# One subtraction instead of two reductions to split the score maxima, in an attention stack on one core

## What was changed

The tile `mx` loses its separate plane for results and gets three buffers instead of two. A maximum is now written as a float32 word into part 0. Its upper 16 bits, read in place as bf16, are the first number; one subtraction of that from the whole word gives the second, written as bf16 into the upper half of part 1. Before, one reduction rounded and negated the maxima to bf16, VectorE waited for it, and a second reduction added the pair and negated it. The rows that go to `q_stack` are now positive, and so the constant rows of the keys are -1 instead of 1. The first `MAX` item of a group waits until ScalarE has read the rows of the group three before (before: for the split of the group two before, on VectorE itself), and the wait inside `SPLIT` for the rows of two groups before is gone.

```diff
+MAX_SETS = 3
-        mx = sb("mx", [P, 2, 2, TH, HALVES, 2, 2])
-        ones_rows = sb("ones_rows", [4, S], BF16)
+        mx = sb("mx", [P, MAX_SETS, TH, HALVES, 2, 2])
+        minus_rows = sb("minus_rows", [4, S], BF16)
...
-                        both_parts = mx[:, G % 2, 1, t].rearrange("p j part a -> p (j part a)").bitcast(BF16)[:, 1::2]
-                        mm = pe.transpose(out[0:8, t * P:(t + 1) * P], both_parts, ident_bf[:, :])
+                        upper_halves = mx[:, G % MAX_SETS, t].rearrange("p j part a -> p (j part a)").bitcast(BF16)[:, 1::2]
+                        mm = pe.transpose(out[0:8, t * P:(t + 1) * P], upper_halves, ident_bf[:, :])
...
-            dve.memset(ones_rows[:, :], 1.0).then_inc(ones_tile_set, 1)
+            dve.memset(minus_rows[:, :], -1.0).then_inc(ones_tile_set, 1)
...
                 if name == "SPLIT":
 
                     G = k
-                    upper = mx[:, G % 2, 1].rearrange("p t j part a -> p (t j) (part a)").bitcast(BF16)[:, :, 1::2]
-                    for j in range(HALVES):
-                        dve.wait_ge(*read_by_dve(("MAX", G // GROUPS, GROUP_BEATS * (G % GROUPS) + GROUP_BEATS - 1, j)))
-                    if G >= 2:
-                        dve.wait_ge(*read_by_act(("ROWS", G - 2, 0, 0)))
-                    settle(dve.tensor_reduce(upper[:, :, 2:4], mx[:, G % 2, 0, :, :, 1].rearrange("p t j a -> p (t j) a").unsqueeze(3), AX_X, ALU.max, negate=True))
-                    dve.tensor_reduce(mx[:, G % 2, 1, :, :, 0].rearrange("p t j a -> p (t j) a"), mx[:, G % 2, :, :, :, 1].rearrange("p both t j a -> p (t j) a both"),
-                                      AX_X, ALU.add, negate=True).then_inc(max_split, 1)
+                    dve.wait_ge(max_read, max(FULL[MAX_USE["MAX", G // GROUPS, GROUP_BEATS * (G % GROUPS) + GROUP_BEATS - 1, j]] for j in range(HALVES)))
+                    words = mx[:, G % MAX_SETS].rearrange("p t j part a -> p (t j) part a")
+                    halves = words.bitcast(BF16)
+                    dve.tensor_tensor(halves[:, :, 1, 1::2], words[:, :, 0], halves[:, :, 0, 1::2], ALU.subtract).then_inc(max_split, 1)
                 elif name == "MAX":
...
-                    if G >= 2 and m % GROUP_BEATS == 0:
-                        dve.wait_ge(max_split, G - 1)
+                    if G >= MAX_SETS and m % GROUP_BEATS == 0 and n == min(MAX_USE["MAX", hc, m, jj] for jj in range(HALVES)):
+                        dve.wait_ge(*read_by_act(("ROWS", G - MAX_SETS, 0, 0)))
                     dve.wait_ge(max_full, FULL[n])
-                    dve.tensor_reduce(mx[:, G % 2, 0, t, j, 1, pair % 2:pair % 2 + 1], max_bank(n), AX_X, ALU.max).then_inc(max_read, 1)
+                    dve.tensor_reduce(mx[:, G % MAX_SETS, t, j, 0, pair % 2:pair % 2 + 1], max_bank(n), AX_X, ALU.max).then_inc(max_read, 1)
```

More of the change, by code:

```diff
@@ L592, in _ @@
                         sp.wait_ge(ones_tile_set, 1)
-                        sp.dma_start(k_stack[MAX_SLOTS, k], ones_rows[:, :].unsqueeze(1).to_broadcast([4, PAIRS, S])).then_inc(ones_set[k], 16)
+                        sp.dma_start(k_stack[MAX_SLOTS, k], minus_rows[:, :].unsqueeze(1).to_broadcast([4, PAIRS, S])).then_inc(ones_set[k], 16)
                     stack(k, 0, c, k_stack, PARTS_K, split_k, SPLIT_K_NO, stacked_k)
@@ L1122, in _ @@
             dve.memset(warm[:, :].bitcast(F32), 0.0).then_inc(first_tile_set, 1)
-            dve.memset(mx[:, :, :, :, :, :, :], 0.0)
+            dve.memset(mx[:, :, :, :, :, :], 0.0)
             dve.memset(half[:, 4:5], 0.0).then_inc(zeros_set, 1)
             dve.memset(half[:, 0:T], -0.5).then_inc(id_ready, 1)
-            dve.memset(ones_rows[:, :], 1.0).then_inc(ones_tile_set, 1)
+            dve.memset(minus_rows[:, :], -1.0).then_inc(ones_tile_set, 1)
             dve.memset(v_ones[:, 0], 0.0).then_inc(v_set[0], 1)
```

## What the kernel has to compute

```python
# blocks 0 to 2, each with its own projections; block 1 and 2 turn q and k by position
scores = einsum('bhqd,bhkd->bhqk', Q, K) * scale          # 512 x 512 per head
attn   = softmax(scores, axis=-1)                          # subtracts each query's maximum
x      = x + gate1 * (einsum('bhqk,bhkd->bhqd', attn, V) @ Wo + bo)
x      = x + gate2 * (gelu(layernorm(x)... @ W1 + b1) @ W2 + b2)
```

## The kernel as it stood

| what | value |
|---|---|
| time, median of 3 runs | 371.65 us (371.48 to 372.47) |
| span of the profiled execution | 369.9 us |
| PE busy | 359.4 us (97%) |
| PE weight loads busy | 204.8 us (55%) |
| VectorE busy | 323.8 us (88%) |
| ScalarE busy | 315.3 us (85%) |
| GpSimd busy | 186.8 us (51%) |

### One profiled run, no edit

The page is one execution under the profiler, slowest core; times in us unless marked ns, Lnnn a source line. Parts: engine busy times, 40 slices in busy tenths (PEclk is TensorE's granted clock), DMA queues, the critical chain, the costliest instruction groups (busy, mean ns, idle before and its releaser), DMA issues.

```text
span 369.9 us, 10416 instructions
## 1 busy us (share of the span) xinstructions
PE 359.4 (97%) x3703; PEld 204.8 (55%) x3704; DVE 323.8 (88%) x769; ACT 315.3 (85%) x632; POOL 186.8 (51%) x290
## 2 busy tenths in 40 slices
PE   8999999999999999999999999999999999999996
PEld 3635444446655555655457555565554564557875
DVE  6389999999999799898999999998999999973672
ACT  6304888999999899889999899999899999998874
POOL 5385899953595143771034792216780102023873
PEclk9989999999999999999999999999999999999999
DMA  7810427310015000014000033000041000000001
GB/s 244 224 41 18 119 82 193 102 45 17 6 31 144 3 2 6 2 45 132 4 0 3 3 90 86 4 2 7 1 133 43 2 4 4 2 4 2 1 3 57
DMA packets 17187, 17.64 MB, mean 48 GB/s; under 512 B 2460, under 2 KB 15454, under 8 KB 17120
## 3 DMA queue, kind: packets, MB, share of 16 engines
q1 hardware_dynamic: 15840, 16.19, 15.7%
q10 hardware_dynamic: 1296, 0.79, 0.9%
HBM read 6.62 MB, written 0.52 MB: 19 GB/s over the span
## 4 chain that ended last, share of the span: by engine, by line
PE 43%; POOL 3%; ACT 2%; issue 1%; DVE 1%; POOLq 0%; ACTq 0%
PE pv_ps L849 14%; PE max_ps L662 7%; PE exp_ps L671 7%; PE max_ps L795 4%; PE exp_ps L782 4%; PE exp_ps L717 1%; PE exp_ps L631 1%; POOL rstd L1171 1%; PE max_ps L631 1%; ACT probs L974 1%; PE exp_ps L834 1%; PE max_ps L652 1%; PE max_ps L753 1%; ACT hid L950 1%; PE exp_ps L760 0%
## 5 line engine op out<-in xcount | busy, mean ns | idle before, releaser
L1151 DVE TENSOR_REDUCE mx<-max_ps 128x1 f32<-128x512 f32 x384 | 240.9, 681 | 7.8 <-PE max_ps L662 6.3
L974 ACT ACTIVATE probs<-exp_ps 128x512 f32<-128x512 f32 x384 | 200.2, 604 | 15.9 <-PE exp_ps L671 14.6
L662 PE MATMUL max_ps<-k_stack,q_stack 64*128 64x512 bf16 x384 | 111.3, 384 | 2.6 <-issue 2.0
L849 PE MATMUL pv_ps<-probs,v_ones 128*32 128x256 f32 x1536 | 103.2, 385 | 0.1
L671 PE MATMUL exp_ps<-q_stack,k_stack 64*128 64x256 bf16 x768 | 98.4, 272 | 1.1 <-DMA q_stack<-mrows 1.1
L1170 POOL TENSOR_SCALAR var_eps<-mv 128x2 f32<-128x2 f32 (+2 forms) x33 | 6.4, 193 | 138.2 <-DVE mv L1008 137.2
L849 PEld LDWEIGHTS pv_ps<-probs,v_ones 128*32 128x32 f32 x1536 | 43.0, 109 | 31.9 <-issue 8.8
L671 PEld LDWEIGHTS exp_ps<-q_stack,k_stack 64*128 64x128 bf16 x768 | 41.9, 94 | 29.5 <-ACT probs L974 13.3
L662 PEld LDWEIGHTS max_ps<-k_stack,q_stack 64*128 64x128 bf16 x384 | 31.9, 93 | 46.2 <-DVE mx L1151 27.2
L782 PE MATMUL exp_ps<-hT,w 128*128 128x256 f32 x96 | 26.7, 397 | 0.1
L1171 POOL TENSOR_TENSOR rstd<-var_eps,half 128x2 f32<-128x2 f32 (+2 forms) x33 | 23.5, 713 | 2.7
(11 more groups left out here) (129 smaller groups left out, 480.9 us busy)
## 6 DMA issues: line engine op xcount, KB each, us to landing
k_stack<-parts SPq DMA_DIRECT2D x36, 128.0 KB, 2.7
q_stack<-parts SPq DMA_DIRECT2D x30, 128.0 KB
w<-in_w_dram SPq DMA_DIRECT2D x4, 448.0 KB, 3.7
w<-in_w_dram SPq DMA_DIRECT2D x4, 256.0 KB, 2.9
w<-in_ada_dram SPq DMA_DIRECT2D x1, 896.0 KB, 5.0
w<-in_rows_dram SPq DMA_DIRECT2D x1, 832.0 KB, 6.8
q_stack<-mrows SPq DMA_DIRECT2D x48, 4.0 KB
x<-in_x_dram SPq DMA_DIRECT2D x2, 256.0 KB, 3.4
```

What stands on the lines that cost most here:

```text
L662: return pe.matmul(max_bank(n), half(q_stack, b, pair, j)[:, t * P:(t + 1) * P], half(k_stack, b, pair, j), start=True, stop=True)
L849: mm = pe.matmul(pv_ps[32 * j:32 * j + 32, cols_of(g // 2)], v_ones[:, b, kt, 4 * g + j, :], probs[:, (4 * i + j) % RING_P, cols_of(of_two ...
L974: act.activation(probs[:, tile % RING_P, :], exp_bank(e), ACT.Exp, scale=SCORE_SCALE[hc // 2 // NB]).then_inc(exp_read, 1)
L1151: dve.tensor_reduce(mx[:, G % 2, 0, t, j, 1, pair % 2:pair % 2 + 1], max_bank(n), AX_X, ALU.max).then_inc(max_read, 1)
```

## Forecast, written ahead of the run

VectorE was taken to set the pace most often, ScalarE close behind. Losing about 0.2 us a group, 9.5 us in all, with 45% counted as time, gave 4.3 us less: 367.4 us, 8 in 10 between 364.0 and 371.0 us.

## Measured

The kernel now needs 0.69% more time.

The kernel with the change took 374.1 us (median of 20 runs, 372.19 to 377.0), the kernel before, run beside it, 371.36 us (20 runs, 370.62 to 375.46). The ratio is 1.0069, 95% interval 1.005 to 1.0087: slower by 0.7%, some 2.6 us (2.7 us between the two medians). The profiled execution spans 372.6 us where before spans 369.9 us.

A forecast was written before the change was run, and what follows sets the result against it.

The forecast's parts named there:

- Which waits TensorE has: TensorE's weight loads wait most for VectorE: 27.2 us in 75 waits for maxima, 5.3 us for the split; ScalarE 13.3 us.
- What the change removes: In each of 48 groups, two VectorE reductions and the wait between them go: 18.9 us, 0.39 us a group.
- The new wait: At a group's first maximum, for the rows of three groups before: never binds, since they lie a group or more ahead.
- What the change adds: One VectorE subtraction on 8 elements a group, priced from a 161 ns row: 0.19 us with idle, 9 us in all.
- its way to the slower side: Each group's subtraction takes some 0.54 us through gapped access, VectorE gains 0.15 us of work: near 374.5 us; slower, chance 0.10.
- How much of VectorE's gain is time: Of VectorE's 9.5 us less work over all groups, about 45% shows as time, 4.3 us; ScalarE and item order limit it.

## Review

### Why the prediction was wrong

The forecast was 367.4 us, faster by 1.1%, in a range of 364.0 to 371.0 us; measured were 374.1 us against 371.36 us before, slower by 0.7%. The main cause: the new subtraction reads two operands from SBUF and stands still while a GpSimd instruction runs (up to 1153 ns for a median of 177 ns); the four stalls that meet GpSimd's busiest stretch, 40 to 80 us, put the kernel 2 us behind. With the subtraction replaced everywhere by a reduction of the same size with one input the kernel took 370.75 us, level with before (370.96 us then, ratio 1.0001); with that done in the first nine of 48 groups alone it took 370.88 us; with it done in the other 39 alone, 372.85 us.

- **Which waits TensorE has.** The prediction read 27.2 us of waits for VectorE's maxima and 5.3 us for the split. That was read rightly, but it isn't time that a quicker VectorE gives back: with the one-input reduction in place of every subtraction the waits for the maxima were 27.3 us in 77, and only those for the split fell, to 2.5 us. The shares of 95 to 96% for VectorE came from two stretches after 160 us; from 40 to 80 us it was 97% busy and GpSimd 90%, and the sum drew on neither.
- **What the change removes.** Two reductions and the idle time at them, 0.39 us in each of 48 groups. Held: both are gone from the trace, and the new buffers and waits with the old reductions took 371.55 us, ratio 1.0017 (0.9995 to 1.0039), so that they cost nothing clear of noise. The new wait was forecast never to bind, and in the profile after VectorE's maxima wait for ScalarE nowhere.
- **What the change adds: this step failed.** The subtraction was priced at 0.19 us a group, from one addition of 161 ns on 4 elements. It took 291 ns in the mean: 177 ns in the median and 13 of 48 longer, up to 1153 ns. In all, VectorE's splits went from 16.2 to 14.0 us busy where 7.7 us was forecast (48 times 161 ns). Even so VectorE saved 4.3 us there with the idle time counted, so the size of the sum alone doesn't make the kernel slower; where the long ones fall does, as said below. The row taken for the price had run with no GpSimd reader in its way. The kernel before held the warning, an addition on 24 elements with both operands in SBUF that took 0.54 us, which the prediction named as its way to the slower side but took for a matter of size and gaps in the access. The 374.5 us given for that way lies near the measured 374.1 us by luck: it had 0.54 us in every group, while the same access with gaps took 177 ns in the median here, and its own terms (0.15 us a group more, 7.2 us, at 45%) come to 3.2 us over 371.65 us, 374.9 us. The timeline of before around it shows what it was:

```profile
18.14 0.67 POOL L1307 TENSOR_TENSOR parts<-work,parts 128x256 bf16<-128x256 f32 x1
18.09 0.18 DVE L1049 TENSOR_TENSOR modv<-max_ps,vec 128x24 f32<-128x24 f32 x1 [3.84 <-PE max_ps L696]
18.31 0.54 DVE L1052 TENSOR_TENSOR modv<-modv,vec 128x24 f32<-128x24 f32 x1
```

  Two additions of the same size stand one behind the other. The one with an operand in PSUM, which began 0.05 us ahead of the GpSimd instruction, passes in 0.18 us; the one with both in SBUF ends at 18.85 us, 0.04 us after GpSimd's 18.81. So the price of such an operation is its own 0.17 us or the rest of the GpSimd instruction it meets, whichever is longer, and must be taken from where the operation will stand. The Trainium skill, "SBUF — State Buffer", section "Who interferes with whom", says that "A DVE instruction with two SBUF inputs contends with a GpSimd instruction that reads SBUF", and that a `tensor_reduce` on this chip never does. This trace agrees on both: up to 1153 ns beside GpSimd's additions for the subtraction, at most 176 ns for the second reduction of before, 14 of which ran wholly inside a GpSimd instruction.

- **Where the stalls fall.** The prediction spread the cost evenly over the groups. Four of the first nine splits stalled (1153, 773, 574 and 910 ns, 2.7 us over the median together), where GpSimd is busy 90% of the time and VectorE 97% of it before the change, so the stall had little slack to go into; by the end of the ninth group's exponentials the kernel was 2.1 us behind, 0.2 us of which was there before the first of these stalls. Nine stalls between 130 and 270 us, 3.0 us over the median together, made the kernel no later than it was: the lag is 2.1 us at 88 us and 1.85 us at 333 us. But they ate a gain. From the ninth to the 47th group the three profiles without subtractions there (the reduction everywhere, in the last 39 groups alone, and everywhere with three more waits in each split) won 2.5, 1.9 and 1.6 us on the kernel before. The three with them won 0.7 us (the reduction in the first nine groups alone) and 0.2 us (the kernel after), and lost 0.4 us (that kernel with the three more waits). In the time that difference doesn't show: with the subtraction kept in the last 39 groups alone the kernel took 370.88 us, with it nowhere 370.75 us, and the intervals reach 0.7 to 1.0 us to either side.
- **A knock-on.** The late VectorE met another GpSimd instruction. A scaling in the layer norm, which the change doesn't touch, took 455 ns in the kernel before and 1034 ns after, beside a 1.28 us product on GpSimd that had begun 0.3 us earlier. That the product holds it up is read from the timeline and wasn't tested by itself; in the two other kernels with the subtraction in the first nine groups it took 1.02 and 1.03 us, in the same place beside the product, and in the other four experiments 0.45 to 0.72 us. The timeline of the kernel before, and then of the kernel after:

```profile
77.38 1.70 POOL L1191 TENSOR_TENSOR wg<-w,gate 128x128 f32<-128x128 f32 x2
77.46 0.46 DVE L1072 TENSOR_SCALAR xhat<-x,mv,rstd 128x128 f32<-128x128 f32 x1
```

```profile
78.28 1.69 POOL L1188 TENSOR_TENSOR wg<-w,gate 128x128 f32<-128x128 f32 x2
79.02 1.03 DVE L1073 TENSOR_SCALAR xhat<-x,mv,rstd 128x128 f32<-128x128 f32 x1
...
80.20 0.41 PE L718 MATMUL exp_ps<-ident,xhat 128*128 128x128 f32 x2 [0.65 <-DVE xhat L1073]
```

  TensorE itself stood idle 0.65 us for it, and 0.7 of the 2.1 us appear in just that group.

- **How much of VectorE's gain is time: this step failed too.** 45% of 9.5 us was forecast, as "VectorE sets the pace most often". The kernel with the one-input reduction as its only split in every group has all of that gain (8.6 us of splits with the idle time before them, for 18.9 us) and no stalls, and is level with before (370.75 against 370.96 us, interval 0.9973 to 1.0029, so at most 1.0 us faster). A part came through in the middle: the 2.5, 1.9 and 1.6 us told above with the stalls, out of some 8 us less VectorE time in those 38 groups (an estimate, 38/48 of 10.3 us). Another part, 4.0 us, became VectorE's waiting for score products, 10.3 us in 30 waits for 6.3 us in 17. Some was given back at the very end, as the next point says. So a share of some 20 to 30% came through in the middle, less was left at the end, and 45% was too much.
- **The last DMA.** The prediction had no term for this. In the kernel after the last group's rows of maxima landed 2.70 us after their DMA's issue, for 1.69 us before, and the exponentials went from 1.85 us behind in the last group but one to 2.78 us behind in the last. TensorE's weight loads waited for those rows 0.41 us before and 1.36 us after:

```profile
331.56 0.36 PEld L671 LDWEIGHTS exp_ps<-q_stack,k_stack 64*128 64x128 bf16 x8 [0.41 <-DMA q_stack<-mrows]
```

```profile
334.36 0.34 PEld L672 LDWEIGHTS exp_ps<-q_stack,k_stack 64*128 64x128 bf16 x8 [1.36 <-DMA q_stack<-mrows]
```

  In the six profiles with the shorter split, an 8 KB packet of the instruction queue starts 1.2 to 1.34 us after that issue, beside the rows' own packets; in the two with both reductions it starts 1.7 us or more after it. That order goes with the landing in all eight profiles, but that the packet delays the rows is not shown. Nor is what places the packet: three more waits a group, which lengthened VectorE's program from 854 to 947 instructions (997 before), moved neither, and a program of 902 instructions with both reductions landed its rows after 1.69 us.

Put together for the profiled executions: 2.1 us behind by 88 us, 0.2 us won back up to the 47th group, 0.9 us at the last DMA, 2.8 us at the last exponential, and 2.7 us in the span.

### What to carry to other kernels

A small elementwise operation on VectorE with both inputs in SBUF is priced by what GpSimd does at that moment as much as by its size (162 to 1153 ns here for the same subtraction): when two one-input reductions are folded into one such operation, look at GpSimd's busy share at each place where it will stand, and read the longest time of the nearest group and not one row. A wait that the profile puts down to one engine isn't a sum that comes back when that engine gets less to do; with TensorE, VectorE and ScalarE all above 90% in the stretches that were read, 10.3 us less of VectorE's time at the splits gave nothing clear of noise (370.75 against 370.96 us). Stalls count by where they fall: 2.7 us of them with VectorE 97% busy made the kernel 2 us late at once, and 3.0 us of them later took the gain that came through there. So place the change by the stretch and not by the average.

### What the runs showed of the hardware

A VectorE subtraction on 8 elements a partition took 162 ns at least and 1153 ns at most, and the long ones, but for one, ended 0.02 to 0.04 us after a GpSimd instruction; the second reduction of before, of 128x16, took 172 to 176 ns in all 48 groups, 14 of them inside a GpSimd instruction.

The last group's DMA of 4 KB from SBUF to SBUF landed after 1.69 us in two profiles and after 2.50 to 2.71 us in six, with an 8 KB instruction packet among its own packets in just those six; whether it is the cause, and what places that packet, stay open.
